# Context of batches 2 and 3 turned by VectorE from block loads instead of by TensorE

**Trace summary.** The page is one execution under the profiler, slowest core; times in us unless marked ns, Lnnn a source line. Parts: engine busy times, 40 slices in busy tenths (PEclk is TensorE's granted clock), DMA queues, the critical chain, the costliest instruction groups (busy, mean ns, idle before and its releaser), DMA issues.

```text
span 153.4 us, 2772 instructions
## 1 busy us (share of the span) xinstructions
PE 145.3 (95%) x952; PEld 130.8 (85%) x952; DVE 93.4 (61%) x225; ACT 63.8 (42%) x120; POOL 56.3 (37%) x67
## 2 busy tenths in 40 slices
PE   7799899999999999999999999999999999999960
PEld 7574599999888899998888899998888999988960
DVE  1657877747587798537777897365875613141524
ACT  3368599977421118663103057462011165520000
POOL 1127899999819614400144018000163100000101
PEclk9999999999999999999999999999999999999998
DMA  4999998875100055760000344000000110000102
GB/s 143 261 352 363 339 395 268 230 134 150 46 2 0 9 208 163 262 188 1 0 2 0 120 157 136 0 0 0 0 0 0 73 68 0 0 2 4 68 0 68
DMA packets 14416, 16.16 MB, mean 105 GB/s; under 512 B 1732, under 2 KB 9412, under 8 KB 14404
## 3 DMA queue, kind: packets, MB, share of 16 engines
q1 hardware_dynamic: 13876, 15.49, 31.3%
q0 software_dynamic: 528, 0.52, 2.2%
HBM read 12.34 MB, written 3.15 MB: 101 GB/s over the span
## 4 chain that ended last, share of the span: by engine, by line
PE 90%; DMA 3%; DVE 3%; SPq 1%; issue 1%; DVEq 0%
PE down_bank L453 12%; PE down_bank L451 12%; PE down_bank L452 12%; PE up_bank L453 8%; PE up_bank L452 7%; PE up_bank L451 7%; PE down_bank L492 5%; PE lat_bank L451 4%; PE lat_bank L452 4%; PE lat_bank L453 4%; DMA ctx<-in_ctx_dram 3%; PE tok_bank L458 2%; PE ctx_bank L458 1%; PE ctx_bank L453 1%; PE ctx_bank L452 1%; PE ctx_bank L451 1%
## 5 line engine op out<-in xcount | busy, mean ns | idle before, releaser
L451 PE MATMUL down_bank<-down_hi,act_hi 128*128 128x512 f32 (+1 forms) x72 | 27.9, 388 | 0.0
L451 PE MATMUL up_bank<-hT_hi,up_hi 128*128 128x256 f32 x96 | 27.3, 284 | 0.0
L453 PE MATMUL up_bank<-hT_hi,up_lo 128*128 128x256 f32 x96 | 27.2, 283 | 0.0
L452 PE MATMUL up_bank<-hT_lo,up_hi 128*128 128x256 f32 x96 | 27.2, 283 | 0.0
L453 PE MATMUL down_bank<-down_hi,act_lo 128*128 128x512 f32 (+1 forms) x72 | 26.5, 369 | 0.0
L452 PE MATMUL down_bank<-down_lo,act_hi 128*128 128x512 f32 (+1 forms) x72 | 26.4, 367 | 0.0
L1219 POOL TENSOR_TENSOR rstd_x<-rstd_x,neg_half 128x1 f32<-128x1 f32 x16 | 9.3, 602 | 39.2 <-DVE rstd_x L937 33.2
L1219 POOL TENSOR_TENSOR rstd_y<-rstd_y,neg_half 128x1 f32<-128x1 f32 x8 | 4.4, 548 | 45.7 <-DVE rstd_y L937 39.3
L451 PEld LDWEIGHTS up_bank<-hT_hi,up_hi 128*128 128x128 f32 x96 | 18.4, 191 | 0.2
L452 PEld LDWEIGHTS up_bank<-hT_lo,up_hi 128*128 128x128 f32 x96 | 18.4, 191 | 0.1
L453 PEld LDWEIGHTS up_bank<-hT_hi,up_lo 128*128 128x128 f32 x96 | 18.4, 191 | 0.0
(11 more groups left out here) (163 smaller groups left out, 337.7 us busy)
## 6 DMA issues: line engine op xcount, KB each, us to landing
xs<-in_x_dram SPq DMA_DIRECT2D x8, 256.0 KB, 4.1
ctx<-in_ctx_dram SPq DMA_DIRECT2D x8, 256.0 KB, 3.9
raw<-in_L_ffn_up_w_dram SPq DMA_DIRECT2D x4, 512.0 KB, 8.0
raw<-in_L_ffn_down_w_dram SPq DMA_DIRECT2D x4, 512.0 KB, 5.5
out_dram<-xs SPq DMA_DIRECT2D x7, 256.0 KB, 2.1
raw<-in_L_ffn_fc_w_dram SPq DMA_DIRECT2D x2, 512.0 KB, 7.6
raw<-in_ctx_dram SPq DMA_DIRECT2D x16, 64.0 KB, 3.1
q_scratch<-normed SPq DMA_DIRECT2D x4, 256.0 KB, 2.0
```

Source lines behind the costliest of these rows:

```text
L451: pe.matmul(to, a_hi, b_hi, start=begins, stop=False)
L452: pe.matmul(to, a_hi, b_lo, start=False, stop=False)
L453: mm = pe.matmul(to, a_lo, b_hi, start=False, stop=ends)
```

**Starting point.**

| | before |
|---|---|
| median of 3 runs | 155.27 us (155.0 to 155.4) |
| profiled execution | 155.22 us, its span 153.4 us |
| granted TensorE clock | 0.996 |
| busy, TensorE / VectorE / ScalarE / GpSimd | 95% / 61% / 42% / 37% |
| chain that ended last | TensorE 90%, DMA 3%, VectorE 3% |
| VectorE's copy of turned context (128x512, PSUM to SBUF), twice | 0.68 us each, at 24.08 and 28.14 us |
| VectorE's transpose of context blocks in the next group (128x512) | 0.70 and 0.69 us, at 58.33 and 59.53 us |
| q of pair 1 centred (`normed`), batch 2 and 3 | 1.41 and 0.49 us |
| VectorE idle between 25 and 32.1 us | 0.84, 0.57 and 1.72 us |
| ScalarE, 19.80 to 33.44 us | one activation after another |
| second down piece issued | 18.86 us at the earliest |

**Computes.**

```python
# x, ctx: (8, 128, 512) fp32; up (512, 1024), down (1024, 512), fc1 (512, 256), expert (256, 256), fc2 (256, 512)
sim = softmax(einsum('ncs,nds->ncd', ctx, layernorm(x)) * 128 ** -0.5, axis=1)
x = x + tanh(g_xattn) * einsum('ncd,nds->ncs', sim, ctx)
h = layernorm(x)
top2 = top_k(h @ gate_w, 2)                       # 8 experts
shared = relu(h @ up_w) ** 2 @ down_w
routed = ((h @ fc1_w) @ expert_w * sum(top2)) @ fc2_w
x = x + tanh(g_ffn) * (layernorm(shared + routed) * gamma + beta)
```

**Patch.** The context blocks of pair 1 are loaded too, behind the first down piece and ahead of gamma, beta and the later down pieces. They go to the tile `y`, which is free until the first group's output. TensorE no longer turns the context of pair 1; VectorE turns the blocks with its transpose, at the place where it copied before. VectorE's transpose leaves the columns in an order of its own, so q of pair 1 is written in that order before TensorE turns it. The unturned context of pair 1 is still loaded, as values.

```diff
+        ctx_blocks_second = y[:].rearrange("p b (c w) -> p b c w", c=BLOCKS)
...
             def load_ctx_blocks(n, b):
                 if n == PAIR:
                     sp.wait_ge(lo_ready["up3"], lo_done("up3"))
-                else:
+                if n > 1:
                     sp.wait_ge(ctxT_ready, nth(n, b) - PAIR)
                 for a in range(BLOCKS):
-                    sp.dma_start(ctx_blocks[quarter(a), b, :, :], blocks_of(ctx_in[PAIR * n + b])[a]
+                    sp.dma_start(ctx_blocks_of(n, b)[quarter(a)], blocks_of(ctx_in[PAIR * n + b])[a]
                                  ).then_inc(ctx_blocks_loaded[b], 16)
...
             load_piece("down0")
+            for b in range(PAIR):
+                load_ctx_blocks(1, b)
             for t, src in ((gamma, ln_gamma), (beta, ln_beta)):
...
                 up(g, 0)
-                if is_first(g):
-                    transpose_ctx(n, 0)
                 up(g, 1)
-                if is_first(g):
-                    transpose_ctx(n, 1)
                 up(g, 2)
...
-                dve.tensor_scalar(normed[:, b, :], xs[:, PAIR * n + b, :], moments["x"][:, b, 0:1], None, ALU.subtract
-                                  ).then_inc(q_ready, 1)
+                x_in, to = xs[:, PAIR * n + b, :], normed[:, b, :]
+                if n == 1:
+                    x_in = x_in.rearrange("p (a k r) -> p k a r", k=KH, a=BLOCKS)
+                    to = to.rearrange("p (k a r) -> p k a r", k=KH, a=BLOCKS)
+                dve.tensor_scalar(to, x_in, moments["x"][:, b, 0:1], None, ALU.subtract).then_inc(q_ready, 1)
...
-            def ctxT_part(n, b):
-                dve.wait_ge(ctxT_made, nth(n, b))
-                dve.wait_ge(scores_made, nth(n, b) - PAIR)
-                dve.tensor_copy(flat(ctxT, b), turned_ctx_bank(n, b)[:]).then_inc(ctxT_ready, 1)
...
                 n = g + 1
                 if is_first(g):
                     make_q(n, 0)
-                    ctxT_part(n, 0)
-                else:
-                    turn_ctx(n, 0)
+                turn_ctx(n, 0)
                 square_lo_part(g, 0)
                 if is_first(g):
                     make_q(n, 1)
-                    ctxT_part(n, 1)
-                else:
-                    turn_ctx(n, 1)
+                turn_ctx(n, 1)
+                if not is_first(g):
                     turn_q(n, 0)
```

More of the change, by code:

```diff
@@ L131, in flamingo_block, with ctx_blocks_of @@
         q_blocks = raw[:, PIECES.index("fc1"), :].rearrange("p (b c w) -> p b c w", b=PAIR, c=BLOCKS)
+        ctx_blocks_second = y[:].rearrange("p b (c w) -> p b c w", c=BLOCKS)
+        def ctx_blocks_of(n, b):
+            return ctx_blocks_second[:, b, :, :] if n == 1 else ctx_blocks[:, b, :, :]
         q_scratch = nc.dram_tensor("q_scratch", [PAIR, P, HID], F32, kind="Internal").ap()
@@ L353, in load_ctx @@
                     sp.wait_ge(v_lo_ready, nth_split(n, b) - PAIR)
-                    if n == PAIR:
-                        sp.wait_ge(ctxT_made, nth(n, b) - PAIR)
                 sp.dma_start(ctx[:, b, :], ctx_in[PAIR * n + b]).then_inc(ctx_loaded[b], 16)
@@ L468, in transpose_ctx @@
                 pe.wait_ge(ctx_loaded[b], 16 * (n + 1))
[L470 to L473, removed]
                 transposed(turned_ctx_bank(n, b), ctx[:, b, :], ctxT_made)
@@ L963, in qT_part, with turn_blocks @@
                 dve.tensor_copy(flat(qT, b), turned_q_bank(n, b)[:]).then_inc(qT_ready, 1)
-            def turn_blocks(to, blocks, loaded, n, b, ready):
-                dve.wait_ge(loaded, 16 * BLOCKS * (n - 1))
+            def turn_blocks(to, blocks, loaded, turns, n, b, ready):
+                dve.wait_ge(loaded, 16 * BLOCKS * turns)
                 dve.wait_ge(scores_made, nth(n, b) - PAIR)
@@ L971, in turn_ctx @@
             def turn_ctx(n, b):
-                turn_blocks(ctxT[:, b, :, :], ctx_blocks[:, b, :, :], ctx_blocks_loaded[b], n, b, ctxT_ready)
+                turn_blocks(ctxT[:, b, :, :], ctx_blocks_of(n, b), ctx_blocks_loaded[b], n, n, b, ctxT_ready)
             def turn_q(n, b):
-                turn_blocks(qT[:, b, :, :], q_blocks[:, b, :, :], q_blocks_loaded[b], n, b, qT_ready)
+                turn_blocks(qT[:, b, :, :], q_blocks[:, b, :, :], q_blocks_loaded[b], n - 1, n, b, qT_ready)
             def score_max(n, b):
```

**Predicted.** TensorE was taken to bound the kernel: 0.88 us of transposes saved, 0.28 us left after the hidden wait, less some 0.2 us of DMA delay, about 0.1 us gain from 155.27 us: 155.15 us, range 154.4 to 156.0.

**After the run.** The kernel now needs 1.8% more time.

| | before | after |
|---|---|---|
| median | 155.25 us (155.0 to 155.4, 6 runs) | 157.93 us (156.72 to 158.85, 6 runs) |
| ratio | | 1.0175, 95% interval 1.0142 to 1.0209 |
| profiled execution | 155.22 us, span 153.4 us | 156.72 us, span 154.9 us |
| granted TensorE clock, by execution | 0.996 | 1.0, 0.988, 0.983, 0.983, 0.996, 0.993 |

The change made the kernel 1.75% slower, some 2.7 us. The profiled execution is the fastest of the six after, so its trace shows only 1.5 us of that; what the others add comes with the fifth and sixth experiment.

The account below looks back on a forecast made before the run.

Parts of the forecast that it names:

- What bounds the kernel, and what is saved: TensorE bounds the kernel; eight context transposes leave its first group, saving 0.88 us; VectorE's transposes replace copies, nothing moves there.
- The hidden wait behind the saving: First latent product: TensorE arrives at 32.64 us, fc1's low part lands at 33.24 us; 0.28 of 0.88 us is left.
- The 0.28 us that I left as gain: At the first latent product: gain left of 0.88 us if the accumulating DMA's landing stays, giving 154.99 us.
- The sum: At the first latent product: 0.28 us gain less some 0.2 us of DMA delay, about 0.1 us left, 155.15 us.
- The delay of that DMA: Accumulating DMA of fc1's low part: the backlog of down weights and x delays it by only some 0.2 us.
- The case that I named as the strongest on the other side: Backlog of 1.4 us delays the accumulating DMA by all of itself; latent product at 34.64 us, time 156.4 us.
- some 200 GB/s for packets of 512 B: Sync queue's eight block loads: 0.5 MB at about 200 GB/s takes about 2.6 us, an estimate.

Follow-up runs that it names:

- the fifth and sixth experiment: Fifth: the change plus fourteen extra matmuls ahead of the first latent product, 157.2 us, ratio 1.0171; sixth: the change once more beside it, 159.66 us, ratio 1.0324.

**Why the prediction was wrong.**

**What bounds the kernel, and what is saved: right.** I expected TensorE to be ahead by the 0.88 us of eight transposes, and VectorE's transposes to cost what its copies did. The scores came earlier accordingly, and VectorE's transposes took 0.69 and 0.70 us against 0.68 for the copies.

**The hidden wait behind the saving: right.** I said that the first latent product needs the low part of fc1, written by an accumulating DMA that landed only 0.28 us before TensorE asked for it, so that most of the saving would turn into a wait. With the change made in full except for its block loads, TensorE waited 0.53 us there and the kernel took 154.75 us, 0.9998 of the time before (0.9983 to 1.0014). The 0.28 us that I left as gain isn't seen in the time. In the trace 0.1 us is: the product started 7.0 us after the DMA's issue instead of 7.1. The sum took the landing for the start of the product, but the product started 0.09 us behind the landing, and the DMA took 6.9 us instead of 6.8.

**The delay of that DMA: the step that failed.** The prediction said that the transfer "already shares the engines with block loads, so I expect only some 0.2 us of delay". It took 8.1 and 8.5 us to land in two traces of the changed kernel instead of 6.8, a delay of 1.3 and 1.7 us. Sharing with pair 2's block loads was no measure for sharing with the backlog: before, the sync queue held 63% and 51% of the engines from 27 to 29 us and was nearly through its large transfers when the accumulating DMA began. After, it held 105% in both microseconds, and down weights and x, not small blocks, stood in the way. In the microsecond from its first packet on, the accumulating DMA moved 83 packets instead of 157. The case that I named as the strongest on the other side, a backlog of 1.4 us that delays the DMA by all of itself, was the one that happened: the delay in the first trace was 1.3 us, and the latent product came 1.12 us later behind the issue, as that case had it. Its 1.4 us rested on some 200 GB/s for packets of 512 B; the stretch with the blocks did move at 225 GB/s, but it moved at 227 with the same bytes in rows of 2 KB, so the rate was right and its reason was not. Its 156.4 us holds no loss of clock, and so it is near the fastest execution, 156.72 us, and not near the median. The sum had a slip too: 0.28 us less 0.2 us is 0.08 us of gain, or 155.19 us, where 155.15 was written; nothing rests on it.

**The main cause, shown.** The eight block loads themselves are the cause: with them the sync queue still works off its backlog when the accumulating DMA runs, so fc1's low part lands late and TensorE waits for it. The kernel before with nothing added but the eight block loads took 158.25 us in the median against 154.86, and its two fastest executions of four alone give a ratio of 1.0137 (1.0091 to 1.0183); its accumulating DMA took 9.8 us in the trace, and TensorE waited 2.6 us for the low part of fc1. The change without them was not slower at all. With the loads of x and context for pair 2 held until the DMA had landed, the change took 154.3 us, ratio 0.996 (0.9934 to 0.9985); the kernel before was not run with that hold, so how much of this is the hold's own gain stays open. It isn't the small packets: the same bytes in rows of 2 KB took 159.12 us.

**A term that the sum lacked: TensorE's clock.** I priced the wait as idle time only. Behind waits of 2.15 us (the change), 2.6 us (the block loads alone) and 3.6 us (the same bytes in rows of 2 KB) in three traces the granted clock averaged 0.51, 0.50 and 0.60 from 36 to 39 us (in this order), that is the lower of the two levels, 1.2 GHz of 2.4, for most of the stretch; behind the wait of 1.76 us in the first trace of the change it stayed at full speed. With fourteen throwaway matmuls in the wait, which is 1.76 and 2.15 us long in the two traces of the change, the clock stayed at 1.00 and the change took 157.2 us against 159.66 for the change beside it. In the traces the lower clock cost 1.57 us between the latent product and the first down matmul. So some 1.6 us of the 4.7 us that the change lost there (159.66 - 154.97) is the clock. In that trace (158.41 us) the late landing cost another 1.5 us: the latent product started 8.58 us after the DMA's issue instead of 7.08. The 1.3 us by which the median lies above the traced execution no trace explains. In the first comparison, at 157.93 us, the executions fall into two threes: 158.24 to 158.85 us at granted clocks of 0.983 to 0.988, and 156.72 to 157.61 us at 0.993 to 1.0. Their means are 1.4 us apart, which fits the same price; only the fastest was traced, so this is an estimate.

The Trainium skill, TensorE: Matmul & The Clock Gate, "Part 1: The HAM clock gate", says that the array has a full and a half rate and that how busy it has been recently decides between them. The 0.22 and 0.12 us from matmul to matmul agree with two such rates, and the fall behind a wait agrees with the rest.

**What to carry to other kernels.**

A load that nothing waits for can still be the costly part of a change. Before adding one, look for what else is in flight when its backlog arrives, above all for transfers on another queue whose end is hidden by less than the backlog: here 0.28 us of cover stood against delays of 1.3 to 3.2 us (landing after 8.1 to 10.0 us instead of 6.8). And when a product is about to wait, price the idle time and the clock behind it; a saving on the engine that bounds the kernel can shorten nothing and lengthen that wait.

**What the runs showed of the hardware.**

- An accumulating DMA of 0.5 MB within SBUF took 6.8 and 6.9 us while the sync queue held 51% to 85% of the engines in the 2 us ahead of its first packets, 8.1 to 10.0 us while it held all of them, and 7.3 us with nothing queued behind the down weights. Its first packet came 2.3 to 3.5 us after its issue.
- In the microsecond from its first packet on, the accumulating DMA had 53% of the engines' time in the changed kernel, with 83 packets, and the sync queue 57%, with 184. The Trainium skill, DMA: Bandwidth & Descriptors, "Queues, rings and completion order", says that each engine takes turns between its queues at the granularity of packets; the two near halves agree, and so do the 57% and 59% in the other trace of the change. In the kernel with the block loads alone its share was 29% in that microsecond, with 45 packets against 212, so a transfer that comes behind a full queue can't count on half. Whether its descriptors were all there to be served by then, no run shows.
- TensorE's clock fell behind waits of 2.15, 2.6 and 3.6 us and held behind one of 1.76 us. It then stayed low for about 3 us of full work.
- In the stretch in which the context blocks, gamma and beta were moved, all DMA engines were busy at 225 GB/s with blocks in packets of 512 B and at 227 GB/s with the same bytes in packets of 2 KB, where the down weights moved at 381. What makes that stretch slow, no run shows.
